# Feed-forward stage with rounded operands: input in groups of four tiles, with silu and scaling on ScalarE and rounding on GpSimd

**Profiler page.** The page is one execution under the profiler, slowest core; times in us unless marked ns, Lnnn a source line. Parts: engine busy times, 40 slices in busy tenths (PEclk is TensorE's granted clock), DMA queues, the critical chain, the costliest instruction groups (busy, mean ns, idle before and its releaser), DMA issues. The chain is left out here.

```text
span 3453.4 us, 94785 instructions
## 1 busy us (share of the span) xinstructions
PE 2884.6 (84%) x35913; PEld 2169.6 (63%) x35915; DVE 1844.7 (53%) x7113; ACT 1151.5 (33%) x4428; POOL 761.3 (22%) x1477
## 2 busy tenths in 40 slices
PE   5889999956888894688899998987447799999988
PEld 3557888843556664456666666665314478888755
DVE  3544444454435444466566666654475844444577
ACT  1223222221232232344445445443224432222222
POOL 2111111101110001345445544545002211111000
PEclk9995555556997795555555555555558955555699
DMA  1000000000000001433443443442000000000000
GB/s 75 2 2 0 0 0 0 0 33 1 2 2 0 1 0 64 96 76 65 87 85 64 86 87 63 79 95 59 37 0 1 2 0 0 0 0 0 0 0 12
DMA packets 106860, 101.37 MB, mean 29 GB/s; under 512 B 95616, under 2 KB 95616, under 8 KB 97536
## 3 DMA queue, kind: packets, MB, share of 16 engines
q1 hardware_dynamic: 106624, 98.13, 13.1%
HBM read 89.68 MB, written 8.39 MB: 28 GB/s over the span
## 5 line engine op out<-in xcount | busy, mean ns | idle before, releaser
L578 POOL TENSOR_TENSOR l2r_beta_s<-l2r_state,l2r_beta_f 128x256 f32<-128x256 f32 x512 | 366.7, 737 | 547.0 <-ACT l2r_state L484 477.9
L484 ACT ACTIVATE l2r_state<-l2r_pre 128x256 f32<-128x256 f32 x512 | 190.5, 416 | 255.4 <-DVE l2r_pre L707 255.4
L381 PE MATMUL l2r_o_ps<-l2r_rows,l2r_outer 32*128 32x128 f32 x2048 | 207.0, 492 | 49.4 <-DVE l2r_rows L699 49.4
L707 DVE TENSOR_TENSOR l2r_pre<-l2r_o_ps,l2r_beta_s 128x256 f32<-128x256 f32 x512 | 193.5, 419 | 67.3 <-PE l2r_o_ps L381 66.2
L369 PE MATMUL l2r_d_ps<-l2r_state,l2r_kq 128*32 128x128 f32 x2056 | 206.3, 419 | 14.9 <-ACT l2r_state L484 13.4
L381 PEld LDWEIGHTS l2r_o_ps<-l2r_rows,l2r_outer 32*128 32x128 f32 x2048 | 139.2, 306 | 77.5 <-issue 70.5
L347 PEld LDWEIGHTS l2r_r_ps<-l2r_r_ring,main_even_layers 128*128 128x128 f32 x512 | 128.9, 312 | 92.4 <-issue 80.2
L699 DVE TENSOR_TENSOR l2r_rows<-l2r_d_ps,main_even_layers 128x128 f32<-128x128 f32 x257 | 74.5, 290 | 172.8 <-PE l2r_d_ps L369 162.0
L334 PEld LDWEIGHTS l2r_lstm_ps<-l2r_h_ring,l2r_w_part 128*128 128x128 bf16 x3072 | 103.5, 105 | 93.3 <-DVE l2r_h_low L693 53.7
L347 PE MATMUL l2r_r_ps<-l2r_r_ring,main_even_layers 128*128 128x8 f32 x512 | 149.3, 365 | 9.6 <-ACT l2r_r_ring L492 9.6
L133 PE MATMUL l3r_acc<-l3r_xw,main_base 128*128 x512 | 154.9, 389 | 1.6 <-issue 1.6
(11 more groups left out here) (536 smaller groups left out, 7542.3 us busy)
## 6 DMA issues: line engine op xcount, KB each, us to landing
l2r_beta_f<-l2r_beta_store SPq DMA_DIRECT2D x256, 256.0 KB, 7.0
main_odd_layers<-in_l SPq DMA_DIRECT2D x1, 4826.5 KB, 14.4
l2r_beta_store<-l2r_beta_tok SPq DMA_DIRECT2D x256, 8.0 KB, 1.5
main_odd_layers<-in_l SPq DMA_DIRECT2D x1, 3672.0 KB, 15.9
l2r_v_store<-l2r_v_part SPq DMA_DIRECT2D x128, 24.0 KB, 2.0
l2r_v_rows<-l2r_v_store SPq DMA_DIRECT2D x16, 192.0 KB, 6.6
main_decay<-in_decay SPq DMA_DIRECT2D x1, 3072.0 KB, 10.5
main_even_layers<-in_l SPq DMA_DIRECT2D x1, 2762.5 KB, 9.9
```

Source lines behind the costliest of these rows:

```text
L381: last = nc.tensor.matmul(o_ps[:, c, 0:P], outer[chunk_rows(c), n // TC % 2, n % TC, :, :].rearrange("p a b -> p (a b)"), rows[chunk_rows( ...
L484: nc.scalar.activation(state[:, h * 2 * P:(h + 1) * 2 * P], pre[:, h * 2 * P:(h + 1) * 2 * P], ACT.Tanh).then_inc(state_ready[h], 1)
L578: nc.gpsimd.tensor_tensor(beta_s[:, half], state[:, half], beta_f[:, q % BETA_SLOTS, n % QUARTER, half], ALU.mult).then_inc(s["bs_ready"], 1)
L707: nc.vector.tensor_tensor(pre[:, half].rearrange("p (c n) -> p c n", c=2), o_ps[:, 2 * h:2 * h + 2, 0:P], beta_s[:, half].rearrange("p (c ...
```

**Starting point.**

| | before |
|---|---|
| median of 3 executions | 3451.38 us (3448.74 to 3456.43) |
| the profiled execution | 3455.16 us, span 3453.4 us |
| TensorE busy | 2884.6 us, 84% of the span |
| VectorE busy | 1844.7 us, 53% |
| ScalarE busy | 1151.5 us, 33% |
| GpSimd busy | 761.3 us, 22% |
| the stage (2458.00 to 2598.00 us of the span) | TensorE 49.99, VectorE 96.14, ScalarE 30.85, GpSimd 5.13 us busy; granted clock 0.50 |

**Reference program.**

```python
def _weight_quant(w):
    scale = 1.0 / jnp.clip(jnp.mean(jnp.abs(w)), 1e-05)
    wq = jnp.clip(jnp.round(w * scale), -1.0, 1.0) / scale
    return w + jax.lax.stop_gradient(wq - w)

def _act_quant(x):
    scale = 127.0 / jnp.clip(jnp.max(jnp.abs(x), axis=-1, keepdims=True), 1e-05)
    xq = jnp.clip(jnp.round(x * scale), -128.0, 127.0) / scale
    return x + jax.lax.stop_gradient(xq - x)

def _bitlinear(x, w):
    return jnp.einsum('bsi,oi->bso', _act_quant(x), _weight_quant(w))
gate = jax.nn.silu(_bitlinear(x, w_gate))          # 128 -> 512
up = _bitlinear(x, w_up)                           # 128 -> 512
return _bitlinear(gate * up, w_down)               # 512 -> 128
# x = x + this
```

**Modification.** The weights' sizes are summed over the partitions by a matmul with a matrix of ones. The input is turned from `src` directly, four tiles into one PSUM tile, and measured by one reduction for the four; ScalarE scales each of the four and adds MAGIC, GpSimd subtracts MAGIC and clamps the four at once, and four turned tiles are copied by one instruction into a buffer. ScalarE computes silu of the gate in one instruction, where sigmoid on ScalarE and a product on VectorE stood, and scales the product of gate and up; GpSimd subtracts MAGIC and clamps it at 127. The clamp at -128 is left out. Most buffers are double, the loops are unrolled in straight-line code, and the order on each engine interleaves neighbouring tiles: on VectorE the addition of tile n-2, then the product of tile n; on ScalarE the copy of the rounded product n-1, the scaling of product n, the gate of n+1 and the output of n-1.

```diff
@@ -1793,132 +1793,241 @@
 BIT_INNER = 512
 BIT_BLOCKS = BIT_INNER // P
+GROUP = 4
 def bit_ffn_stage(nc, tag, src, x, w, ident, ident_bf):
     with ExitStack() as stack:
         mem = Memory(nc, stack, tag)
-        size, size_all, mean, winv = (mem.sb(n, [P, 3]) for n in ("size", "size_all", "mean", "winv"))
+        NT = TOK // P
+        NG = NT // GROUP
+        size, mean, winv = (mem.sb(n, [P, 3]) for n in ("size", "mean", "winv"))
+        ones = mem.sb("ones", [P, P])
...
-        y = mem.sb("y", [P, 2, P])
-        top, quant, back = mem.sb("top", [P, 2, 1]), mem.sb("quant", [P, 2, 1]), mem.sb("back", [P, 2, 2])
-        top_p, quant_p, back_p = mem.sb("top_p", [P, 1]), mem.sb("quant_p", [P, 1]), mem.sb("back_p", [P, 2, 1])
-        num = mem.sb("num", [P, P])
-        yq, yq_t = mem.sb("yq", [P, P], BF16), mem.sb("yq_t", [P, P], BF16)
...
+        magic = mem.sb("magic", [P, 1])
+        top, quant, back = mem.sb("top", [P, NT]), mem.sb("quant", [P, NT]), mem.sb("back", [P, 2, NT])
+        top_p, quant_p, back_p = (mem.sb(n, [P, NT]) for n in ("top_p", "quant_p", "back_p"))
+        num, yq = mem.sb("num", [P, GROUP, P]), mem.sb("yq", [P, GROUP, P], BF16)
+        yq_t = mem.sb("yq_t", [P, 2, GROUP, P], BF16)
+        act_gate, prod, pnum = mem.sb("act_gate", [P, 2, BIT_INNER]), mem.sb("prod", [P, 2, BIT_INNER]), mem.sb("pnum", [P, 2, BIT_INNER])
+        pq, pq_t = mem.sb("pq", [P, 2, BIT_INNER], BF16), mem.sb("pq_t", [P, 2, BIT_BLOCKS, P], BF16)
+        out = mem.sb("out", [P, 2, P])
+        y_ps = mem.ps("y_ps", [P, GROUP, P])
+        yq_ps = y_ps[:, :, :].rearrange("p a b -> p (a b)").bitcast(BF16)[:, 0:GROUP * P].rearrange("p (a b) -> p a b", b=P)
+        pq_ps = mem.ps("pq_ps", [P, 2 * CHUNK], BF16)
...
         with nc.Block() as block:
             @block.gpsimd
             def _(pool):
-                pool.wait_ge(s["size_ready"], 1)
-                nc.gpsimd.partition_all_reduce(size_all[:, :], size[:, :], P, RADD).then_inc(s["all_ready"], 1)
...
+                def round_input(g):
+                    pool.wait_ge(s["num_ready"], GROUP * (g + 1))
+                    if g >= 1:
+                        pool.wait_ge(s["yq_psum"], g)
+                    nc.gpsimd.tensor_scalar(yq[:, :, :], num[:, :, :], MAGIC, 127.0, ALU.subtract, ALU.min).then_inc(s["yq_ready"], 1)
+                def round_prod(n):
+                    pool.wait_ge(s["pnum_ready"], n + 1)
+                    if n >= 2:
+                        pool.wait_ge(s["pq_psum"], n - 1)
+                    nc.gpsimd.tensor_scalar(pq[:, n % 2, :], pnum[:, n % 2, :], MAGIC, 127.0, ALU.subtract,
+                                            ALU.min).then_inc(s["pq_ready"], 1)
+                nc.gpsimd.memset(ones[:, :], 1.0).then_inc(s["ones_ready"], 1)
+                round_input(0)
+                for n in range(NT):
+                    round_prod(n)
+                    if n % GROUP == 1 and n // GROUP + 1 < NG:
+                        round_input(n // GROUP + 1)
             @block.tensor
             def _(pe):
...
+                def turn_input(g):
+                    if g >= 1:
+                        pe.wait_ge(s["num_ready"], GROUP * g)
+                        pe.wait_ge(s["yq_t_ready"], g)
+                    for m in range(GROUP):
+                        last = nc.tensor.transpose(y_ps[:, m, :], src[:, (GROUP * g + m) * P:(GROUP * g + m + 1) * P], ident)
+                    last.then_inc(s["y_psum"], 1)
+                def turn_integers(g):
+                    pe.wait_ge(s["yq_ready"], g + 1)
+                    for m in range(GROUP):
+                        last = nc.tensor.transpose(yq_ps[:, m, :], yq[:, m, :], ident_bf)
+                    last.then_inc(s["yq_psum"], 1)
+                def gate_and_up(n):
+                    g, m = divmod(n, GROUP)
+                    pe.wait_ge(s["yq_t_ready"], g + 1)
+                    if n >= 2:
+                        pe.wait_ge(s["gate_ready"], n - 1)
+                        pe.wait_ge(s["prod_ready"], n - 1)
+                    nc.tensor.matmul(gate_ps[:, n % 2, :], yq_t[:, g % 2, m, :], wq[:, 0, :], start=True, stop=True).then_inc(s["gate_psum"], 1)
+                    nc.tensor.matmul(up_ps[:, n % 2, :], yq_t[:, g % 2, m, :], wq[:, 1, :], start=True, stop=True).then_inc(s["up_psum"], 1)
+                def turn_prod(n):
+                    pe.wait_ge(s["pq_ready"], n + 1)
+                    if n >= 1:
+                        pe.wait_ge(s["pq_t_ready"], n)
+                    for m in range(BIT_BLOCKS):
+                        last = nc.tensor.transpose(pq_blocks[:, m, :], pq[:, n % 2, m * P:(m + 1) * P], ident_bf)
+                    last.then_inc(s["pq_psum"], 1)
                 def down(n):
...
+                    pe.wait_ge(s["pq_t_ready"], n + 1)
+                    if n >= 1:
+                        pe.wait_ge(s["out_ready"], n)
                     for m in range(BIT_BLOCKS):
...
+                        last = nc.tensor.matmul(out_ps[:, 0:P], pq_t[:, n % 2, m, :], wq[:, 2, m * P:(m + 1) * P],
                                                 start=(m == 0), stop=(m == BIT_BLOCKS - 1))
                     last.then_inc(s["out_psum"], 1)
+                def turn_output(n):
                     pe.wait_ge(s["out_ready"], n + 1)
...
+                    if n >= 1:
+                        pe.wait_ge(s["x_added"], n)
+                    nc.tensor.transpose(turn_ps[:, 0:P], out[:, n % 2, :], ident).then_inc(s["turn_psum"], 1)
+                turn_input(0)
+                pe.wait_ge(s["ones_ready"], 1)
+                pe.wait_ge(s["size_ready"], 1)
+                nc.tensor.matmul(out_ps[:, 0:3], ones[:, :], size[:, :], start=True, stop=True).then_inc(s["all_psum"], 1)
                 turn_integers(0)
...
+                pe.wait_ge(s["wq_ready"], 1)
+                gate_and_up(0)
+                for n in range(NT + 1):
+                    if n >= 1:
+                        turn_prod(n - 1)
+                    if n % GROUP == 3 and n + 1 < NT:
+                        turn_integers(n // GROUP + 1)
+                    if n + 1 < NT:
+                        gate_and_up(n + 1)
+                    if n >= 1:
+                        down(n - 1)
+                    if n % GROUP == 0 and n // GROUP + 1 < NG:
+                        turn_input(n // GROUP + 1)
+                    if n >= 1:
+                        turn_output(n - 1)
             @block.scalar
             def _(act):
...
+                def scale_input(n):
+                    g, m = divmod(n, GROUP)
+                    act.wait_ge(s["quant_ready"], g + 1)
+                    if m == 0 and g >= 1:
+                        act.wait_ge(s["yq_ready"], g)
+                    nc.scalar.activation(num[:, m, :], y_ps[:, m, :], ACT.Identity, bias=magic[:, :],
+                                         scale=quant[:, n:n + 1]).then_inc(s["num_ready"], 1)
+                def copy_integers(g):
+                    act.wait_ge(s["yq_psum"], g + 1)
+                    if g >= 2:
+                        act.wait_ge(s["up_psum"], GROUP * (g - 1))
+                    nc.scalar.activation(yq_t[:, g % 2, :, :], yq_ps, ACT.Identity).then_inc(s["yq_t_ready"], 1)
+                def gate(n):
                     act.wait_ge(s["gate_psum"], n + 1)
...
+                    if n >= 2:
+                        act.wait_ge(s["prod_ready"], n - 1)
+                    nc.scalar.activation(act_gate[:, n % 2, :], gate_ps[:, n % 2, :], ACT.Silu,
+                                         scale=back[:, 0, n:n + 1]).then_inc(s["gate_ready"], 1)
+                def scale_prod(n):
+                    act.wait_ge(s["quant_p_ready"], 2 * (n + 1))
+                    if n >= 2:
+                        act.wait_ge(s["pq_ready"], n - 1)
+                    nc.scalar.activation(pnum[:, n % 2, :], prod[:, n % 2, :], ACT.Identity, bias=magic[:, :],
+                                         scale=quant_p[:, n:n + 1]).then_inc(s["pnum_ready"], 1)
+                def copy_prod(n):
                     act.wait_ge(s["pq_psum"], n + 1)
...
+                    if n >= 2:
+                        act.wait_ge(s["out_psum"], n - 1)
+                    nc.scalar.activation(pq_t[:, n % 2, :, :], pq_blocks, ACT.Identity).then_inc(s["pq_t_ready"], 1)
+                def scale_output(n):
                     act.wait_ge(s["out_psum"], n + 1)
...
+                    if n >= 2:
+                        act.wait_ge(s["turn_psum"], n - 1)
+                    nc.scalar.activation(out[:, n % 2, :], out_ps[:, 0:P], ACT.Identity, scale=back_p[:, n:n + 1]).then_inc(s["out_ready"], 1)
+                act.wait_ge(s["magic_ready"], 1)
+                for n in range(GROUP):
+                    scale_input(n)
+                copy_integers(0)
+                gate(0)
+                for n in range(NT + 1):
+                    if n >= 1:
+                        copy_prod(n - 1)
```

(94 more changed lines are left out.)

53 lines of the change are left out of this document (removed).

**Forecast.** VectorE's chain was taken to pace the old stage, 7.44 us a tile. First gate 2469.2 + loop 70.5 + input turns 3 + tail 8.5 = 2551, 46 us earlier; predicted 3406 us, range 3390 to 3426.

**Effect.** Faster: a run takes 1.7% less time than it did.

The change makes the kernel faster. Measured at first: 3389.66 us (3388.97 to 3401.04, four executions) against 3453.08 us for the kernel before on the same chip, ratio 0.9825, 95% interval 0.9801 to 0.9849. Measured once more later: 3397.89 us (3394.64 to 3413.55, five) against 3457.78 us, ratio 0.9839, interval 0.9813 to 0.9864. By the medians that is 60 to 63 us.

What follows compares the result with a forecast made beforehand.

Steps and rivals of the forecast that it cites:

- VectorE's chain sets the pace: Old stage's loop: quantizing the input, silu product and rounding stand on VectorE in one order, 7.44 us a tile.
- The slowest ring goes through the output and its addition, at 4.7 us; GpSimd's fits inside.: New loop: silu, output scaling, turn, addition, product, its scale and scaling take 4.7 us a tile; GpSimd's loop takes 3.75.
- GpSimd's ring: New loop: rounding 1.85, turn 0.65, copy 0.6, scaling 0.65, together 3.75 us a tile; 5.6 if two operations double rounding.
- The input turns on TensorE add about 3 us.: New loop: the extra input turns on TensorE add about 3 us in all, beside 70.5 us for 15 tiles.
- The first gate at 2469.2: Stage start: first gate at 2469.2 instead of 2477.48, as a matmul with ones replaces GpSimd's reduction, saving about 9 us.
- The table load: Stage start: a table load for the new silu on ScalarE may cost another 1.3 us.
- The tail: End of the stage: the last tile's tail takes about 8.5 us.
- The stages behind should keep their times.: Stages after the changed one: their times should stay as before.
- Denser work may lift the clock, for 2 to 4 us: TensorE stood at the lower of its two clocks; denser work may lift it, for 2 to 4 us more.
- a cost of straight-line code: Unrolled code instead of loops may cost 2 to 4 us in instruction fetches, as much as a lifted clock gains.

Runs made afterwards that it cites:

- first pair of traces: One profiled execution each of the kernel before and the changed kernel: spans 3453.4 and 3386.9 us, stage 139.3 and 87.8 us.
- second trace of the changed kernel: The changed kernel profiled once more, unchanged, beside the kernel before: stage 87.8 us (2454.8 to 2542.6), gain 59.9 us.
- five traces with the changed stage: Changed kernel twice, and with product ahead of addition, rounding on VectorE, or both: stage starts 2450.8 to 2467.3 us.
- the three with the old stage: Kernel before, unchanged, with silu alone, and with the matmul sum alone: stage starts at 2459.3, 2459.5 and 2461.8 us.

**Why the prediction was right on the direction and on most of the mechanism, and short by 15 to 18 us.**

**Main cause.** The stage is 51.5 us shorter, 139.3 to 87.8 us, and 44.2 of these lie between the first sigmoid or silu and the last addition: the tiles of its loop follow each other faster, 4.47 us apart on average instead of 7.44. In the kernel before, the pace was a ring of two parts, VectorE's work on the product and the way through TensorE and ScalarE to the addition:

```profile
2526.84 0.43 DVE L1974 TENSOR_SCALAR l2f_pq<-l2f_pnum 128x512 bf16<-128x512 f32 x1
...
2529.27 0.37 ACT L1907 ACTIVATE l2f_out<-l2f_out_ps,l2f_back_p 128x128 f32<-128x128 f32 x1 [0.70 <-PE l2f_out_ps L1872]
...
2530.31 0.29 DVE L1979 TENSOR_TENSOR main_x<-l2f_turn_ps,main_x 128x128 f32 x1 [1.27 <-PE l2f_turn_ps L1877]
...
2531.30 0.75 DVE L1959 SCALAR_TENSOR_TENSOR l2f_prod<-l2f_up_ps,l2f_back,l2f_act_gate 128x512 f32<-128x512 f32 x1
...
2534.29 0.43 DVE L1974 TENSOR_SCALAR l2f_pq<-l2f_pnum 128x512 bf16<-128x512 f32 x1
```

From the end of one rounded product (2527.27) it is 3.04 us to the addition, and from there 4.41 us on VectorE to the end of the next rounded product (2534.72). In the changed kernel the silu product (0.78 us), the rounding (0.89) and the turn, the copy and the down projection of the product (2.00, up to the scaling of the output) no longer stand in the ring, and silu on ScalarE (0.57) does: together 3.1 us, and the ring went from 7.45 to 4.42. One part was taken out by itself: with silu in one instruction of ScalarE and all else as before, the tiles came 6.66 us apart, 0.78 less, and the stage took 12.3 us less. The other parts are read from the rows and no run parts them. The start of the stage is the second cause: with the sum by a matmul in place of partition_all_reduce, and all else as before, the stage took 8.9 us less and the stretch behind it 2.9 less. In the changed kernel 7.4 us of the 8.9 are left, as four tiles have to be measured, scaled and rounded before the first gate and a table load stands ahead of silu.

**"VectorE's chain sets the pace, since quantizing the input, the silu product and rounding all stand on it in one order."** Half right. The silu product and the rounding stood in the ring; quantizing the input did not. VectorE did it (2527.32 to 2529.05) while the turn, the copy and the down projection ran on TensorE and ScalarE, and then still waited 1.27 us for the turned output; such waits came to 24.7 us in 16 tiles. So by these rows moving the input's work away from VectorE gained nothing by itself in the steady loop, and the way of the product through TensorE and ScalarE, 3.04 us a tile, was the part of the pace that the prediction did not name.

**"The slowest ring goes through the output and its addition, at 4.7 us; GpSimd's fits inside."** Right in kind, too long by 0.3. With the product put ahead of the addition the tiles came 4.09 us apart instead of 4.47, GpSimd's ring now setting the pace (4.00 us in a plain tile, where 3.75 was forecast), and with the rounding on VectorE in 0.43 us instead of 1.92 they still came 4.39 apart. The ring took 4.42. The terms that were mis-sized: about 0.13 us of small gaps that are not there; silu, counted with 0.69, is 0.57 from its start to the start of the output's scaling, as the next instruction of ScalarE begins before the last has ended; product to scaling, 2.00 instead of 2.10. The other way went the scaling of the product, 0.72 from start to start (with a duration of 0.81) instead of 0.65. The page "ScalarE: Activation LUTs" of the Trainium skill, section "What ACT_TABLE_LOAD costs", states an overlap of about 93 ns for such a pair, and the trace agrees: 0.81 less 0.72 is 0.09. It also says that each operand that is a pointer to one value per partition adds about 93 ns, by which the scaling, with two of them, takes longer than silu with one: 0.81 against 0.67 us here, though its operands also lie elsewhere (SBUF, not PSUM) and no run parts the two.

**"The input turns on TensorE add about 3 us."** They added about 1.4, and only where the rounded inputs are turned. The four turns of the inputs themselves cost nothing that can be seen:

```profile
2499.80 1.06 PE L1861 MATMUL l2f_y_ps<-main_base,main_y 128*128 128x128 f32 x4
...
2500.76 0.67 ACT L1943 ACTIVATE l2f_act_gate<-l2f_gate_ps,l2f_back 128x512 f32<-128x512 f32 x1
...
2501.32 0.35 ACT L1963 ACTIVATE l2f_out<-l2f_out_ps,l2f_back_p 128x128 f32<-128x128 f32 x1
```

The four turns run from 2499.80 to 2500.86, while ScalarE still scales and does silu; the output that TensorE has to turn next is ready only at 2501.67. The turns of the rounded inputs stand ahead of the next gate product, and that waits for ScalarE's copy of them:

```profile
2512.73 0.59 ACT L1937 ACTIVATE l2f_yq_t<-l2f_y_ps 128x512 bf16<-128x512 bf16 x1
...
2513.38 0.61 PE L1876 MATMUL l2f_gate_ps<-l2f_wq,l2f_yq_t 128*128 128x512 bf16 x1 [0.75 <-ACT l2f_yq_t L1937]
...
2514.88 0.37 ACT L1963 ACTIVATE l2f_out<-l2f_out_ps,l2f_back_p 128x128 f32<-128x128 f32 x1 [0.17 <-PE l2f_out_ps L1892]
...
2516.02 0.74 DVE L2006 SCALAR_TENSOR_TENSOR l2f_prod<-l2f_up_ps,l2f_back,l2f_act_gate 128x512 f32<-128x512 f32 x1
```

Silu begins 0.82 us after the scaling instead of 0.72, and the output's scaling 0.86 after silu instead of 0.57. This product comes 4.88 us after the last one, and so it is in three tiles, 0.47 more than 4.41 each. The loop was forecast 7.4 us too long: 73.5 for the 15 distances, 66.1 from the first silu to the last (2461.50 to 2527.55). The ring's 0.3 us a tile makes 4.4 of that and the turns 1.6; the last 1.4 lie in the first two distances, 3.44 and 3.99 us from silu to silu, as the ring through the addition has not closed yet.

**"The first gate at 2469.2", 9.9 us after the stage's first row.** It came after 10.7. The table load, 1.28 us, was foreseen and cost about 0.5: in the kernel before the sigmoid began 0.25 us after TensorE began the up product (2477.23, 2477.48), here silu began 0.79 after it (2460.71, 2461.50), as the load ended only at 2461.48. The tail, forecast at 8.5, took 9.7 us from the last silu to the end of the last addition, 1.92 of them rounding on GpSimd and 1.0 the last product's wait for an addition (it begins 1.70 us after its silu, the first product 0.72). Together 2 us the other way. So the stage up to its last addition became 5.4 us shorter than forecast, 86.5 instead of 91.9.

**"The stages behind should keep their times."** Wrong by 3 us. GpSimd's partition_all_reduce cost the kernel before twice: GpSimd began it 9.08 us after its operand, and in the attention behind, its first two-input instruction waited 7.16 us, of which 2.9 reached the path. With the matmul in its place both waits were gone, in the changed kernel and with that part alone. The page "GPSIMD Engine Reference" of the Trainium skill, section "2.1 Instruction dispatch", says that the first call to a freshly loaded kernel pays about 6 us for loading code, without a row in the profile. The profile shows nothing in either wait, and both are longer than that figure, at 9.1 and 7.2 us; that it is code loading in both is argued from that page, not shown by a run. A transfer of 3 MB for a later stage ran beside the first wait, issued at 2458.44. It ran in the same way with the matmul sum, where nothing waited; whether it made the reduction's wait longer is open.

**What stays open.** Stage and attention start account for 54.5 us. In the first pair of traces 8.5 us more lie ahead of the changed stage and 3.4 far behind it, in code that is the same; in the second trace of the changed kernel they were 4.5 and 1.4. So of the 15 to 18 us that the forecast gain was short, 5.4 lie in the stage, 3 in the start of the attention, and the rest in these stretches, for which the prediction had no term. The start of the stage varied from 2450.8 to 2467.3 us among five traces with the changed stage and the same code ahead, and the three with the old stage lie between these, so most of the 8.5 is taken to be spread. The part behind the attention's start took 821.7 to 824.4 us in those five and 825.1 to 825.3 in three traces with the old stage; whether one or two us of that belong to the change was not settled. The range, 3390 to 3426, hardly allowed for such a spread: the first median, 3389.66, lies just below its lower end, the second, 3397.89, inside. "Denser work may lift the clock, for 2 to 4 us" did not come: the granted clock was 0.52 on average over the stage, 0.54 in the second trace, and the stage took 87.8 us in both. Of a cost of straight-line code no row shows anything: the plain tiles of the unrolled loop are all 4.41 or 4.42 us apart.

**What to carry to other kernels.**

Write down every ring of the loop with its time, from start to start of the rows and not by adding durations, and rank them: the slowest gives the pace, the next one tells how much an improvement can give (here 4.4, 4.0 and 3.4 us a tile). Do not take a busy engine for the pace: look whether it waits once a tile, for work that is done inside such a wait costs nothing (here VectorE's quantizing of the input). On an engine that works in order, put the instruction that waits for the far end of the pipeline behind the one that feeds its front. And price a rare library instruction by the row behind it as well, on its own engine and in the next stage, not by its own 0.43 us.

**What the runs showed of the hardware that was not expected.**

- partition_all_reduce, 0.43 us long, brought two waits on GpSimd, 9.08 us ahead of it and 7.16 us ahead of the first TENSOR_TENSOR of a later stage; copies and a memset between them did not wait.
- GpSimd's TENSOR_SCALAR with two operations took 1917 ns for 128x512 f32 to bf16, 3.7 ns a column; with one operation it was 923 ns for 128x256 in the attention stage, 3.6 ns a column, so the second operation seems to cost little (the two also differ in output type and operand, and no run parts these); the rounding of the product took 0.43 us on VectorE.
- TensorE's granted clock stood at 0.50 (1.2 GHz) through the stage in spite of the denser work, but for about 3 us: 0.91 on average between 2501 and 2504 us and 1.00 (2.4 GHz) in the last two of them, right after the four input turns of 2499.80. The turn of an output took 0.33 us there instead of 0.47, and the one distance between products that it fell into was 4.27 us instead of 4.41. In the second trace there were two such stretches, two such stretches, and the stage took 87.8 us again.
